# Non-local attention: the output projection in channel-by-query layout, once for a pair of query blocks

### What is the reference?

```python
g_x = _proj(x, Wg, bg).transpose(0, 2, 1)
theta_x = _proj(x, Wt, bt).transpose(0, 2, 1)
phi_x = _proj(x, Wp, bp)
f = jnp.einsum('bnd,bdm->bnm', theta_x, phi_x)
f_div_C = jax.nn.softmax(f, axis=-1)
y = jnp.einsum('bnm,bmd->bnd', f_div_C, g_x)
y = y.transpose(0, 2, 1).reshape(b, Wg.shape[0], h, w)
W_y = jnp.einsum('od,bdhw->bohw', Ww, y) + bw[None, :, None, None]
return W_y + x
```

### What was edited?

The blocks are taken in another order, so that the same queries of both images are neighbours or nearly so; the last partner of a pair is finished two blocks later for both. For a pair, w_out is the stationary operand, and each image's sums move through it into its own half of the partitions of one bank. The result has the layout of the output, so it isn't transposed back. The reciprocals are in queries-by-image layout instead: ScalarE repeats them over 64 columns (after tile 11), TensorE transposes them (after tile 14), ScalarE copies them to SBUF (after tile 15). VectorE scales after tile 18 and adds bias and x after tile 20, both on 128x512, and one transfer stores both images. Denominators are still turned and summed once per block.

```diff
-REST = 3584 // 4
+YSB = 4
+ORDER = [(0, 0), (0, 1), (1, 0), (1, 1)] + [(j, c) for c in range(2, CHUNKS) for j in range(PER_CORE)]
+PAIRS = [(ORDER.index((0, c)), ORDER.index((1, c))) for c in range(CHUNKS)]
...
-        AFTER_Z, AFTER_OUT, AFTER_BACK = 8, 18, 28
-        END_Z, END_OUT, END_BACK = ({9: BLOCKS - 3, 20: BLOCKS - 2}, {14: BLOCKS - 3, 25: BLOCKS - 2},
-                                    {18: BLOCKS - 3, 30: BLOCKS - 2})
+        AFTER_Z, AFTER_RZ, AFTER_REPEAT, AFTER_SPREAD, AFTER_RZ_COPY, AFTER_OUT, AFTER_X1 = 8, 9, 11, 14, 15, 18, 20
+        END_Z = {9: BLOCKS - 3, 20: BLOCKS - 2}
...
+        def pair_after(g, t, at):
+
+            return [p for p, blocks in enumerate(PAIRS) if g == max(blocks) + 2 and t == at]
...
-            def project_out(f):
-
-                free_bank("out", f)
-                bank = ring_bank("out", f)
-                pe.wait_ge(y_ready, f + 1)
-                for i in range(4):
-                    mm = nc.tensor.matmul(ps[:, bank, i * C:(i + 1) * C], ysb[:, f % 2, i * P:(i + 1) * P], w_out,
+            def project_out(p):
+
+                free_bank("out", p)
+                pe.wait_ge(y_ready, max(PAIRS[p]) + 1)
+                for j, f in enumerate(PAIRS[p]):
+                    mm = nc.tensor.matmul(ps[C * j:C * j + C, ring_bank("out", p), :], w_out, ysb[:, f % YSB, :],
                                           start=True, stop=True)
                 mm.then_inc(out_mm, 1)
...
-            def transpose_back(f):
-                free_bank("back", f)
-                bank = ring_bank("back", f)
-                pe.wait_ge(yn_ready, f + 1)
+            def spread_reciprocals(p):
+
+                free_bank("spread", p)
+                pe.wait_ge(rz_repeated, p + 1)
                 for i in range(4):
-                    mm = nc.tensor.transpose(ps[:, bank, i * P:(i + 1) * P], yn[:, i, :], ident)
-                mm.then_inc(back_mm, 1)
-
+                    mm = nc.tensor.transpose(ps[:, ring_bank("spread", p), i * P:(i + 1) * P],
+                                             repeated[:, i, :], ident)
+                mm.then_inc(rz_mm, 1)
...
+            def repeat_reciprocals(p):
+
+                act.wait_ge(rz_ready, p + 1)
...
+                nc.scalar.copy(repeated[:].rearrange("p i (j n) -> p (i j) n", n=C),
+                               rz[:].rearrange("p i (j o) -> p (i j) o", o=1).broadcast_to([P, 4 * PER_CORE, C]))\
+                    .then_inc(rz_repeated, 1)
+
+            def copy_reciprocals(p):
+
+                act.wait_ge(rz_mm, p + 1)
...
+                nc.scalar.copy(rz_wide[:], ps[:, ring_bank("spread", p), :]).then_inc(rz_wide_ready, 1)
...
+            def scale(p):
+
+                dve.wait_ge(out_mm, p + 1)
+                dve.wait_ge(rz_wide_ready, p + 1)
...
+                nc.vector.tensor_tensor(osb[:], ps[:, ring_bank("out", p), :], rz_wide[:], ALU.mult).then_inc(scaled, 1)
+
+            def add_x1(p):
+
+                dve.wait_ge(scaled, p + 1)
+                nc.vector.scalar_tensor_tensor(out=osb[:], in0=osb[:], scalar=out_bias,
+                                               in1=xb[:, p * CH:(p + 1) * CH], op0=ALU.add,
+                                               op1=ALU.add).then_inc(o_ready, 1)
...
             join_late()
-            normalize(BLOCKS - 3)
+            invert(CHUNKS - 2)
             add_last_quad(1)
-            add_x1(BLOCKS - 3)
+            add_last_quad(2)
             sum_z(BLOCKS - 2)
-            add_last_quad(2)
+            scale(CHUNKS - 2)
             add_last_quad(3)
-            normalize(BLOCKS - 2)
+            add_x1(CHUNKS - 2)
             add_last_quad(4)
-            add_x1(BLOCKS - 2)
             copy_last_denominator()
             sum_z(BLOCKS - 1)
-            normalize(BLOCKS - 1)
-            add_x1(BLOCKS - 1)
+            invert(CHUNKS - 1)
+            scale(CHUNKS - 1)
+            add_x1(CHUNKS - 1)
```

More of the change, by code:

```diff
@@ L49, with pair_of @@
            "out_bias": [P, 1], "w_twice": [CI, P], "g_bias": [CI, 1]}
+ORDER = [(0, 0), (0, 1), (1, 0), (1, 1)] + [(j, c) for c in range(2, CHUNKS) for j in range(PER_CORE)]
+PAIRS = [(ORDER.index((0, c)), ORDER.index((1, c))) for c in range(CHUNKS)]
 def columns(n):
-    return n // CHUNKS, slice(n % CHUNKS * CH, (n % CHUNKS + 1) * CH)
+    j, c = ORDER[n]
+    return j, slice(c * CH, (c + 1) * CH)
+def pair_of(f):
+    return next(p for p, blocks in enumerate(PAIRS) if f in blocks)
 def project(nc, pe, both, c):
@@ L146, in __init__ @@
         self.tmax = sb("tmax", [P, 2, 4, CHUNKS])
-        self.yn = sb("yn", [P, 4, P])
+        self.zeros = sb("zeros", [P, 4, P])
         self.nmax = sb("nmax", [P, 4 * (KR + ROWS)])
@@ L176, in _ @@
         pool.wait_ge(both.consts1_set, 2)
-        nc.gpsimd.memset(both.yn[:], 0.0).then_inc(both.consts1_set, 1)
+        nc.gpsimd.memset(both.zeros[:], 0.0).then_inc(both.consts1_set, 1)
         pool.wait_ge(both.consts1_set, 3)
@@ L681, in _ @@
             for _ in range(4):
-                nc.tensor.matmul(ps[:, QBANK + 1, :], both.yn[:, 0, :], both.yn[:].rearrange("p a b -> p (a b)"),
+                nc.tensor.matmul(ps[:, QBANK + 1, :], both.zeros[:, 0, :], both.zeros[:].rearrange("p a b -> p (a b)"),
                                  start=True, stop=True)
@@ L754, in layer1_attention @@
         w_out, out_bias, ident = both.const["w_out"], both.const["out_bias"], both.const["ident"]
-        xb, yn, ones, ps, gt = both.xb, both.yn, both.ones, both.ps, both.gt
-        ysb = sb("ysb", [P, 2, CH])
+        xb, repeated, ones, ps, gt = both.xb, both.zeros, both.ones, both.ps, both.gt
+        quads_first = sb("quads_first", [P, 4, CH])
+        ysb = sb("ysb", [P, YSB, CH])
         osb = sb("osb", [P, CH])
         zsum = sb("zsum", [P, CH])
-        quads_late = sb("quads_late", [P, 3, 4, CH])
-        sb("rest", [P, REST])
+        quads_late = sb("quads_late", [P, 2, 4, CH])
+        rz_wide = sb("rz_wide", [P, CH])
         prob = sb("prob", [P, PRING, CH])
@@ L768, in layer1_attention @@
         nmax = both.nmax
-        rz = sb("rz", [P, 4, 1])
-        zq = sb("zq", [P, 4, 1])
+        rz = sb("rz", [P, 4, PER_CORE])
+        zq = sb("zq", [P, 2, 4, PER_CORE])
         def quad_sum(g, b):
             i = g % 2 * 2 + b
-            return quads_early if i == 0 else quads_late[:, i - 1]
+            return quads_early if i == 0 else quads_first if i == 1 else quads_late[:, i - 2]
         def quad(g, k):
@@ L808, in layer1_attention @@
         rz_ready = sem("rz_ready")
-        yn_ready = sem("yn_ready")
-        back_mm = sem("back_mm")
+        rz_repeated = sem("rz_repeated")
+        rz_mm = sem("rz_mm")
+        rz_wide_ready = sem("rz_wide_ready")
+        scaled = sem("out_scaled")
         o_ready = sem("o_ready")
@@ L869, in layer1_attention @@
                 turns += [("slot", n) for n in slots_after(g, t)]
-                turns += [("turn", f) for f in z_after(g, t)] + [("out", f) for f in out_after(g, t)] + [("back", f) for f in back_after(g, t)]
+                turns += [("turn", f) for f in z_after(g, t)]
+                turns += [("spread", p) for p in pair_after(g, t, AFTER_SPREAD)]
+                turns += [("out", p) for p in pair_after(g, t, AFTER_OUT)]
                 turns += [("row", g + 1)] if g + 1 < BLOCKS and t == AFTER_ROW else []
-        turns += [("z", BLOCKS - 1), ("turn", BLOCKS - 1), ("out", BLOCKS - 1), ("back", BLOCKS - 1)]
+        turns += [("z", BLOCKS - 1), ("turn", BLOCKS - 1), ("out", CHUNKS - 1), ("spread", CHUNKS - 1)]
         turn_of = {turn: i for i, turn in enumerate(turns)}
@@ L889, in _ @@
                     sp.dma_start(to[rows, :].bitcast(F32), both.high[source, :].bitcast(F32)).then_inc(far_in, 16)
[L890 to L894, removed]
+            for p in range(CHUNKS):
+                sp.wait_ge(o_ready, p + 1)
+                sp.dma_start(out.rearrange("j c n -> (j c) n")[:, p * CH:(p + 1) * CH], osb[:])\
+                    .then_inc(o_stored, 16)
+            sp.wait_ge(o_stored, 16 * CHUNKS)
         def wait_quad_summed(engine, g, k):
@@ L991, in free_bank @@
                     pe.wait_ge(z_ready, n + 1)
-                elif kind == "out":
-                    pe.wait_ge(yn_ready, n + 1)
+                elif kind == "spread":
+                    pe.wait_ge(rz_wide_ready, n + 1)
                 else:
-                    pe.wait_ge(o_ready, n + 1)
+                    pe.wait_ge(scaled, n + 1)
             def max_slot(n):
@@ L1002, in max_slot @@
                     pe.wait_ge(near_in[k // 4 % COPY_SEMS], near_count(k // 4))
-                if m == CHUNKS and k == 0:
+                if m == ORDER.index((1, 0)) and k == 0:
                     pe.wait_ge(both.far_low_in, 2 * 16)
@@ L1032, in weighted_sum @@
                     mm = nc.tensor.matmul(ps[CI * (t % 4):CI * (t % 4) + CI, SUMS, :],
-                                          gt[:, t, g // CHUNKS * CI:(g // CHUNKS + 1) * CI],
```

(53 more changed lines are left out.)

### Where does the old version spend its time?

One profiled execution on the slowest core, in us unless ns is written; L12 is line 12 of the kernel. 1 busy time (PEld: TensorE's weight loads), 2 busy tenths in 40 slices (PEclk: granted clock), 3 DMA queues, 4 the chain that ended last, 5 costly groups with the idle time before them and its releaser, 6 DMA issues.

```text
span 613.0 us, 10313 instructions; the slowest of 8 cores (598.7 to 613.0 us)
## 1 busy us (share of the span) xinstructions
PE 589.8 (96%) x3972; PEld 345.1 (56%) x3972; DVE 492.7 (80%) x763; ACT 333.2 (54%) x616; POOL 418.2 (68%) x239
## 2 busy tenths in 40 slices
PE   7999999888999999999999999999999999999987
PEld 2345545466766555656566565665656656565342
DVE  2477787898879987888888888888888888888692
ACT  2140321414223676767677676776767767677760
POOL 3027586788920639888888888887888878888800
PEclk9998888888886999999999999999999999999998
DMA  8521000000439387977979779797797977979400
GB/s 179 129 56 27 1 2 1 2 3 22 99 86 207 70 180 146 198 154 157 201 142 201 156 151 202 151 198 157 145 210 142 206 151 150 205 147 198 87 9 18
DMA packets 15152, 75.79 MB, mean 124 GB/s; under 512 B 2496, under 2 KB 2496, under 8 KB 7488
## 3 DMA queue, kind: packets, MB, share of 16 engines
q0 software_dynamic: 8352, 60.82, 49.7%
q1 hardware_dynamic: 6464, 14.05, 9.9%
q10 hardware_dynamic: 288, 0.27, 0.2%
HBM read 5.93 MB, written 2.10 MB: 13 GB/s over the span
## 4 chain that ended last, share of the span: by engine, by line
PE 80%; DVE 10%; POOL 3%; issue 3%; ACT 1%; DMA 1%; POOLq 1%; SPq 0%; DVEq 0%
PE ps L1116 20%; PE ps L1008 18%; PE ps L1032 18%; PE ps L603 7%; DVE tmax L1191 3%; PE ps L620 3%; PE ps L651 3%; PE ps L1053 2%; PE ps L652 2%; DVE av L414 2%; DMA xw<-in_x 1%; PE ps L1071 1%; PE ps L1017 1%; PE ps L659 1%; PE ps L1062 1%
## 5 line engine op out<-in xcount | busy, mean ns | idle before, releaser
L1191 DVE TENSOR_REDUCE tmax<-ps 128x1 f32<-128x512 f32 x512 | 317.7, 683 | 57.5 <-PE ps L1008 57.3
L1178 ACT ACTIVATE prob<-ps 128x512 f32<-128x512 f32 x512 | 267.3, 605 | 105.1 <-PE ps L1116 104.5
L1116 PE MATMUL ps<-th,ph 100*128 100x512 f32 x512 | 214.6, 425 | 1.1 <-ACT prob L1178 0.7
L1008 PE MATMUL ps<-ph,th 96*128 96x512 f32 x512 | 212.1, 416 | 0.3
L1116 PEld LDWEIGHTS ps<-th,ph 100*128 100x128 f32 x512 | 97.0, 191 | 77.8 <-issue 49.8
L1032 PE MATMUL ps<-prob,gt 128*32 128x512 f32 x1024 | 124.5, 604 | 0.0
L923 POOL TENSOR_TENSOR quads_late<-prob 128x2048 f32<-128x2048 f32 x22 | 101.0, 4593 | 25.7 <-ACT prob L1178 25.7
L1008 PEld LDWEIGHTS ps<-ph,th 96*128 96x128 f32 x512 | 99.5, 194 | 23.3 <-DVE tmax L1191 6.4
L555 POOL TENSOR_TENSOR acc<-acc,av 128x512 f32<-128x512 f32 x49 | 63.3, 1292 | 22.5 <-DVE av L414 18.3
L414 DVE TENSOR_TENSOR av<-ps,vp 128x512 f32<-128x512 f32 x72 | 47.7, 685 | 19.9 <-PE ps L652 19.8
L1032 PEld LDWEIGHTS ps<-prob,gt 128*32 128x32 f32 x1024 | 27.0, 110 | 61.8 <-issue 38.9
(11 more groups left out here) (104 smaller groups left out, 507.6 us busy)
## 6 DMA issues: line engine op xcount, KB each, us to landing
quads_late<-prob POOLq DMA_DIRECT2D x43, 1024.0 KB, 8.8
quads_early<-prob POOLq DMA_DIRECT2D x15, 1024.0 KB, 8.7
xw<-in_x SPq DMA_DIRECT2D x16, 297.0 KB, 6.1
out_dram<-osb SPq DMA_DIRECT2D x16, 128.0 KB, 8.9
th<-kp SPq DMA_DIRECT2D x16, 64.0 KB, 2.0
ph<-kp SPq DMA_DIRECT2D x16, 64.0 KB, 2.0
th<-kp SPq DMA_DIRECT2D x2, 512.0 KB, 8.6
ph<-kp SPq DMA_DIRECT2D x2, 512.0 KB, 9.7
```

What stands on the lines that cost most here:

```text
L1008: nc.tensor.matmul(ps[:, ring_bank("slot", n), :], th[j][0:KR, q0:q0 + P], ph[j][0:KR, (k // 4) * CH:(k // 4 + 1) * CH], start=True, stop= ...
L1116: nc.tensor.matmul(ps[:, n % SCORE_BANKS, :], ph[j][0:KR + ROWS, t * P:(t + 1) * P], th[j][0:KR + ROWS, cols], start=True, stop=True).then ...
L1178: nc.scalar.activation(prob[:, prob_slot(g, t), :], ps[:, (MT * g + t) % SCORE_BANKS, :], ACT.Exp).then_inc(exp_done, 1)
L1191: nc.vector.tensor_reduce(tmax[:, m % 2, k % 4, k // 4:k // 4 + 1], ps[:, ring_bank("slot", n), :], AX_X, ALU.max).then_inc(max_free, 1)
```

### What were the times without the change?

| what | value |
|---|---|
| time, median of 3 (lowest to highest) | 617.28 us (614.33 to 618.51) |
| the profiled execution: time, span of its slowest core | 614.74 us, 613.0 us |
| TensorE, VectorE, ScalarE, GpSimd busy, share of the span | 96%, 80%, 54%, 68% |
| chain that ended last: TensorE, VectorE | 80%, 10% |
| L1053, 128 matmul instructions, mean of one | 268 ns |
| L1071, 64 matmul instructions, mean of one | 281 ns |
| L1256, 16 scalings of 128x256, mean of one | 425 ns |
| L1272, 16 additions of 64x512, mean of one | 745 ns |
| L1163, 16 ScalarE copies of 128x512 out of PSUM, mean of one | 586 ns |
| L414, VectorE product of 128x512 with one operand in PSUM, mean of one | 685 ns |

### What did the forecast say?

The prediction took TensorE to bound the attention stage. A gain of 8.8 us, less 0.8 (last block), 2.0 (final chain) and 0.3 (small stalls), left 5.7 us less: 611.5 us, range 607 to 617.

### Did it help?

Slower: a run takes 5.6% more time than it did.

The changed kernel takes 653.86 us (median of 5, 649.61 to 680.57) against 617.28 us. The ratio is 1.056, with a 95% interval of 1.050 to 1.063. In the profiled execution (653.39 us) the cores span 633.9 to 651.6 us, where they spanned 598.7 to 613.0 us before. Some executions are disturbed by a lower clock on a die (680.57 us here, 674.44 and 677.13 us of the kernel before beside the experiments); they stand in the medians, while the ratio goes by undisturbed ones alone.

What follows compares the result with a forecast made beforehand.

Steps and rivals of the forecast that it cites:

- TensorE sets the pace, and the rest is slack: Attention stage: TensorE busy all 48 us of the stretch, VectorE 40.41 us, GpSimd 39.43 us; only TensorE's work counts in full.
- VectorE has less work than before: Attention stage: the change reduces VectorE's work; no size was given and no loss was charged for it.
- Two projections side by side cost 1.0 us: Paired output projection on TensorE: two matmuls of 512 columns into different array halves take 1.0 us together.
- A gain of 8.8 us by block 14: Attention up to block 14: 13 old finishes cost 17.5 us, six new pairs at 1.45 us cost 8.7 us.
- slower restarts: TensorE after each finish: projection's 0.81 us becomes about 0.9 us, transposing back's 0.36 us about 0.45 us.
- The last block costs 0.8 us: Last block: ScalarE waits nearly 4 us for reciprocals after tile 11; 0.8 us charged, as the old kernel also stalled.
- The final chain costs 2.0 us: End of kernel: two ScalarE copies of 0.59 us, scaling 0.69 instead of 0.42 us, hand-offs, doubled store: 2.0 us.
- the 5.7 us of the sum: Whole kernel: predicted net saving, 8.8 - 0.8 - 2.0 - 0.3 (small stalls) = 5.7 us.
- The named way to a bad end: Two projections run one after the other (5.4 us more over six pairs), last block's stall costs full 4 us: near 620 us.

### Why was the prediction wrong?

The forecast was 611.5 us; the measured time is 653.86 us, against 617.28 us before.

**The main cause.** VectorE's addition of bias and x read both operands from SBUF and was placed two tiles after the scaling, where it started about 0.7 us after GpSimd's running sum of 128x2048. It then had to wait until that sum was over: 4.42 us in place of 0.75 us, six times per core. Each time TensorE stood about 2 us (1.68 and 0.32 us). The proof is two runs: moving the addition to directly behind the scaling, ahead of GpSimd's start, took the time to 614.57 us, and putting seven such additions into the kernel before, without anything of the change, took it from 615.21 to 647.07 us. With one of the operands in PSUM and the place unchanged, the addition took 0.74 us beside the running sum, and the kernel 622.98 us.

The Trainium skill states this rule in "SBUF — State Buffer", section "Who interferes with whom": a VectorE instruction with two SBUF inputs contends with a GpSimd instruction that reads SBUF, and the order of issue decides which of the two blocks. The traces agree: the addition ended 0.55 us after GpSimd, and when it was first, GpSimd's sum took 4.75 us in place of 4.56. The section also says that tensor_reduce doesn't contend on trn2; seven maxima over SBUF beside GpSimd took 0.60 us each.

**Where the loss went.** On core 1 of the changed kernel the twelve blocks from 2 to 13 took 322.2 us; with the addition moved, 301.9 us. The 20.3 us are six stalls: two of 2.5 us, and four of 3.8 us, in which the clock's lower level came on top (4 x 1.4 = 5.5 us). On core 6 the same blocks took 341.9 us: another 20 us, in which its clock was 0.82 over 192 us where that of core 1 was 0.98. The slowest core sets the time, so the kernel lost both.

Point by point:

- *"TensorE sets the pace, and the rest is slack"*: right for the kernel before (25.4 us a block, no gap). The step that failed is its second half together with "VectorE has less work than before". Its work did shrink; but a wait of 3.7 us in one piece isn't covered by slack that is spread over 24 us, since four PSUM banks bridge only part of it. The prediction priced the addition by its work and didn't ask which memory its operands lie in and what GpSimd does at that time. The profile of before had the hint, two VectorE sums of the same size with both operands in SBUF, the first while GpSimd worked and the second after it had finished:

```profile
L1209 DVE TENSOR_TENSOR quads_early<-quads_early,prob 128x2048 f32<-128x2048 f32 x2 | 8.3, 4153 | 0.1
L1238 DVE TENSOR_TENSOR quads_late<-quads_late,prob 128x2048 f32<-128x2048 f32 x3 | 6.9, 2289 | 0.1
```

- *Two projections side by side cost 1.0 us*: right. They hold the next tile back by 1.01 us, and the transposition by 0.36 us. With both a block takes 25.96 us in place of 24.36 us, which is 1.6 us, where 1.45 was counted: the score and maxima tiles of such a block take another 0.24 us.
- *A gain of 8.8 us by block 14*: too large. With the addition moved, the thirteen blocks from 2 to 14 took 325.73 us in place of 329.29 us (means of the eight cores): 3.56 us. The term that was mis-sized most is what a block gains when its projection and transposition go: 1.35 us were counted (0.81 and 0.36 us, and 0.18 us for slower restarts), and a block without a pair became 25.42 - 24.36 = 1.06 us shorter. Added up from one start to the next, the 0.81 and 0.36 us are gone from it; the restarts are not: the 64 score and maxima tiles take 16.23 us in place of 16.12 us. Why they do was not tried. TensorE's weight loads for the scores waited 28.3 us in all for ScalarE's exponentials, 9.6 us before, but their matmuls waited 1.2 us for them, 0.7 us before, so that wait isn't shown to be the cause.
- *The last block costs 0.8 us*: too small. ScalarE did wait for the reciprocals, 3.3 to 3.8 us, and the last interval between copies of the sums took 28.34 us in place of 26.28 us (means of the eight cores, which differ by up to 1.7 us in both kernels): 2.06 us.
- *The final chain costs 2.0 us*: from the last copy to the end it was 7.65 in place of 6.51 us, 1.14 us.
- These terms, as measured, come to 3.56 - 2.06 - 1.14 = 0.36 us less, and the whole stretch from block 0's copy to the end to 385.6 us in place of 385.9 us. So even with the addition well placed the change gains next to nothing (614.57 beside 615.21 us), and the 5.7 us of the sum would have been missed.
- *The named way to a bad end* (projections one after the other, 620 us) didn't happen; the actual one was in no sentence.

**What stays open.** The stretches at 0.81 on some cores in the attention stage came in the two kernels with the contended addition, and not in the profiled execution of the one in which VectorE was held up as long by its own work. Whether the contention brings them or chance does, one profile each doesn't settle. The mean clocks of all executions lean to the first without proving it: they are under 0.90 on two to six cores in all five executions of the changed kernel and on four cores in one of four of the kernel before with the seven additions, and on no core in six executions of the one in which VectorE was held up by its own work; but also on four cores in one of six with the product in PSUM, and on one die in two executions of the kernel before, where no such addition contended.

### What carries over to other kernels?

Before a VectorE instruction with two SBUF operands is put into a schedule in which GpSimd works, look in the timeline for what GpSimd starts at that place: an instruction of 0.75 us can take as long as what is left of GpSimd's. Keep one operand in PSUM, or start ahead of GpSimd; here one constant (tile 18 in place of 20) was worth 39 us, by times taken on two occasions on which the kernel before had 617.28 and 615.21 us. Slack counted over a block doesn't cover one long wait: compare the wait with what the buffers between the engines bridge, and add the lower clock that follows a stop.

### What did the runs show that was not expected?

- On cores at a granted clock of 1.00, a stop of TensorE of 1.7 us was mostly followed by 3 us and more at the lower level (19 of 24 blocks of the changed kernel on cores 0, 1, 4 and 5), and one of 2.24 us nearly always (45 of 48 blocks on all cores); stops cut into pieces of 0.9 us and less were not (clock 1.00 throughout, 28.3 us a block in place of 30.27 us). Where the clock was already 0.81, some stops of 0.93 us were followed by it too (core 6 of the changed kernel, at 457 and 518 us).
- Keeping the product in PSUM cures the contention and has its own price: the bank stays in use until the addition two tiles later, TensorE stood 0.87 us for it, and each block with a pair took 27.1 us in place of the 25.96 us with the addition right behind the scaling.
- The granted clock of 0.81 comes in stretches of up to 150 us on pairs of cores, in the kernel before too (cores 2 to 5 between 41 and 190 us, in the layer ahead of the attention), where these cores start the attention 12 us later than the others.
